# One load queue for the first group, spare rows cleared later, and the gate product between the 'up' tiles

## What was changed

Three edits. The twelve key loads of the first group's two halves are issued by SyncE, in the order of every other group, and ScalarE issues none and waits for no spare row; SyncE waits for a buffer's spare rows when it first loads that buffer, and stores the first group's maxima ahead of the loads of the second group's halves. GpSimd clears the spare rows of buffers 1 and 2 behind the local masks. The gate product of the MoE and VectorE's work on it stand behind the first two of the four 'up' tiles, and each up tile waits for its own half of the transposed rows.

```diff
@@ TensorE, after_f
-            pe_rows(pe, f_gt[:, :], f"{tag} gate", f"{tag} ht2", b, E8)
-            yield 0.8
             for j in range(UPS):
+                if j == UPS // 2:
+                    pe_rows(pe, f_gt[:, :], f"{tag} gate", f"{tag} ht2", b, E8)
+                    yield 0.8
                 bank = D_RING.fill(pe, f"{tag} up", wide=True, hold=1)
                 for u in range(2):
                     f = 2 * (j % (FB // 2)) + u
+                    A_RING.wait_drained(pe, f"{tag} ht2", j // (FB // 2) - CPB)
...
-        def load_half(eng, g, half, which):
+        def load_half(eng, g, half):
...
-                for w in which:
+                for w in range(2):
...
-        def load_first(eng, w):
-
-            for half in range(2):
-                eng.wait_ge(s_stored[half], STORES)
-                load_half(eng, groups[0], half, (w,))
@@ ScalarE
             yield from act_qkv(act, "a0", 0, a_bc, 0)
-            for i in range(BUFFERS):
-                act.wait_ge(s_spare[i], 2)
-            load_first(act, 1)
             yield from act_first_loop(act)
@@ VectorE, after_f: the statements on the gate bank (copy, eight
@@ maxima of 8, copy, subtract) move from before this loop into it
                 for j in range(UPS):
+                    if j == UPS // 2:
+                        yield 0
+                        bank = D_RING.take(dve, f"{tag} gate")
...
@@ SyncE
-            for i in range(BUFFERS):
-                sp.wait_ge(s_spare[i], 2)
...
             def load(g, half):
-                if g.n >= BUFFERS:
+                if g.n < BUFFERS:
+                    sp.wait_ge(s_spare[g.n], 2)
+                else:
...
-                load_half(sp, g, half, (0, 1))
+                load_half(sp, g, half)
...
             store(0, 0)
-            load_first(sp, 0)
+            load(groups[0], 0)
+            load(groups[0], 1)
+            rows(groups[0], 0)
             load(groups[1], 0)
-            rows(groups[0], 0)
+            rows(groups[0], 1)
             load(groups[1], 1)
-            rows(groups[0], 1)
             load(groups[2], 0)
             load(groups[2], 1)
@@ GpSimd
-            for i in range(1, BUFFERS):
-                clear_spare(g_, i)
-            for i in range(1, BUFFERS):
-                pool.wait_ge(s_spare[i], 2)
             link(keep(loc_n[:, :, 0:P], [[0, 2], [1, P]], -1, 0))
             by_half(loc_t[:, :, P:2 * P], [0, P], -1, 1)
             g_.memset(VALL[:, :, :, HD:HD + 1], 1.0).then_inc(s_local, 1)
+            for i in range(1, BUFFERS):
+                clear_spare(g_, i)
+                pool.wait_ge(s_spare[i], 2)
```

More of the change, by code:

```diff
@@ L1477, in after_f @@
                 yield from normalise(Z, f"m{n}{b}", b, True, False)
[L1478 to L1489, removed]
-                for j in range(UPS):
+                for j in range(UPS):
+                    if j == UPS // 2:
+                        yield 0
+                        bank = D_RING.take(dve, f"{tag} gate")
+                        v.tensor_copy(LG[:, at, :], bank[:, 0:TPB * E8].rearrange("p (t e) -> p t e", t=TPB)).then_inc(D_RING.empty, 1)
+                        dve.wait_ge(D_RING.empty, D_RING.taken)
+                        for t in range(b * TPB, (b + 1) * TPB):
+                            last = v.max(SR[:, t, :], LG[:, t, :])
+                        link(last)
+                        gs, gt = gsum[:, at], gtop[:, at, :]
+                        link(v.tensor_copy(gs, SR[:, at, 0]))
+                        v.tensor_tensor(SR[:, at, :], SR[:, at, :], gs[:, :, None].broadcast_to([P, TPB, E8]),
+                                        ALU.subtract).then_inc(s_gd, 1)
+                        D_RING.made.add(f"{tag} gd")
                     yield 0
```

## What the kernel has to compute

```python
x = x + attn_a(layernorm(x))   # 16 heads of 8, window 128, plus a path over 64 pooled tokens, gated
x = x + ffn(layernorm(x))      # stage F0
x = x + attn_b(layernorm(x))   # attention over channels, 16 heads of 64
x = x + ffn(layernorm(x))      # stage F1, same weights as F0

def ffn(x):                    # B, S, D = 2, 1024, 128; 16 heads of 8; ED = 512
    x = x + causal_attention(rmsnorm(x, n1_w)) @ o_w.T
    h = rmsnorm(x, n2_w)
    gp = softmax(h @ gate_w.T)                       # 8 experts
    ew = top2(gp); ew = ew / (sum(ew) + 1e-9)
    return x + (silu(h @ up_w.T) @ down_w.T) * sum(ew)
```

## Baseline

| | us |
|---|---|
| median of 3 runs | 993.31 (985.66 to 994.99) |
| the profiled execution | 993.89, span 992.1 |
| TensorE busy | 774.6 (78%) |
| VectorE busy | 678.6 (68%) |
| ScalarE busy | 470.3 (47%) |
| GpSimd busy | 198.8 (20%) |
| mean granted TensorE clock | 0.913 |
| chain that ended last, shares | PE 49%, DVE 35%, SPq 4%, ACT 4%, issue 4%, DMA 3%, ACTq 1% |

### Its profile

The page is one execution under the profiler, slowest core; times in us unless marked ns, Lnnn a source line. Parts: engine busy times, 40 slices in busy tenths (PEclk is TensorE's granted clock), DMA queues, the critical chain, the costliest instruction groups (busy, mean ns, idle before and its releaser), DMA issues.

```text
span 992.1 us, 17572 instructions
## 1 busy us (share of the span) xinstructions
PE 774.6 (78%) x7033; PEld 354.6 (36%) x7033; DVE 678.6 (68%) x1185; ACT 470.3 (47%) x600; POOL 198.8 (20%) x257
## 2 busy tenths in 40 slices
PE   4588899888677787788788785888888678887767
PEld 2244555443232222233433331434333224342235
DVE  7476674776587687777575775876767598678433
ACT  3235353345234466655344573443544645456731
POOL 7310600030010411122102060121121511202220
PEclk9699979999796899999987997999989999999988
DMA  2312511102210021010000013000000220000000
GB/s 65 112 48 65 169 33 35 33 18 77 53 33 17 17 81 33 22 30 18 17 1 2 1 39 99 25 17 18 1 2 1 85 61 23 11 18 3 22 1 22
DMA packets 45568, 35.39 MB, mean 36 GB/s; under 512 B 10760, under 2 KB 45232, under 8 KB 45360
## 3 DMA queue, kind: packets, MB, share of 16 engines
q1 hardware_dynamic: 43104, 33.34, 11.9%
q10 hardware_dynamic: 2384, 0.94, 0.4%
HBM read 23.37 MB, written 10.49 MB: 34 GB/s over the span
## 4 chain that ended last, share of the span: by engine, by line
PE 49%; DVE 35%; issue 4%; ACT 4%; SPq 4%; DMA 3%; ACTq 1%; POOL 0%; DVEq 0%
PE pv_bank L610 13%; DVE neg_max L1259 11%; DVE neg_max_low_keys L1259 8%; PE wide_bank L552 6%; PE wide_bank L580 5%; PE wide_bank L828 3%; PE wide_bank L844 3%; SPq L1002 3%; PE wide_bank L560 3%; PE wide_bank L643 3%; PE wide_bank L783 2%; PE wide_bank L587 2%; DVE stats L1277 2%; ACT probs L1042 2%; DVE qk_split L1311 1%
## 5 line engine op out<-in xcount | busy, mean ns | idle before, releaser
L1042 ACT ACTIVATE probs<-wide_bank 128x1024 f32<-128x1024 f32 (+2 forms) x392 | 361.1, 933 | 348.1 <-PE wide_bank L580 234.8
L1259 DVE TENSOR_REDUCE neg_max<-wide_bank 128x4 f32<-128x1024 f32 (+3 forms) x256 | 269.2, 1069 | 121.1 <-PE wide_bank L560 120.2
L610 PE MATMUL pv_bank<-probs,v_all 128*9 128x512 f32 (+3 forms) x2112 | 212.2, 488 | 3.2 <-ACT pv_t L1019 2.6
L580 PE MATMUL wide_bank<-q_rows,k_rows 64*128 64x512 bf16 (+3 forms) x1056 | 149.5, 328 | 79.3 <-DVE neg_max L1259 33.3
L552 PE MATMUL wide_bank<-k_rows,q_rows 62*128 62x256 bf16 (+3 forms) x1024 | 149.5, 334 | 64.6 <-DMA k_rows<-qk_parts 20.3
L1259 DVE TENSOR_REDUCE neg_max_low_keys<-wide_bank 128x2 f32<-128x1024 f32 x128 | 154.5, 1221 | 54.1 <-PE wide_bank L552 53.8
L1683 POOL TENSOR_SCALAR_AFFINE_SELECT probs<-probs 128x512 f32<-128x512 f32 x128 | 83.5, 655 | 526.2 <-ACT probs L1042 526.0
L552 PEld LDWEIGHTS wide_bank<-k_rows,q_rows 62*128 62x128 bf16 x1024 | 43.4, 97 | 226.2 <-issue 72.3
L580 PEld LDWEIGHTS wide_bank<-q_rows,k_rows 64*128 64x128 bf16 x1056 | 44.7, 97 | 164.5 <-DVE neg_max L1259 48.3
L610 PEld LDWEIGHTS pv_bank<-probs,v_all 128*9 128x9 f32 x2112 | 35.3, 90 | 75.5 <-issue 56.7
L560 PE MATMUL wide_bank<-causal_n,ident_by_half 64*128 64x128 bf16 (+2 forms) x768 | 57.3, 229 | 0.0
(11 more groups left out here) (244 smaller groups left out, 799.1 us busy)
## 6 DMA issues: line engine op xcount, KB each, us to landing
qk_parts<-qk_split SPq DMA_DIRECT2D x12, 768.0 KB, 3.8
q_rows<-qk_parts SPq DMA_DIRECT2D x96, 48.0 KB
k_rows<-qk_parts SPq DMA_DIRECT2D x92, 48.0 KB
q_rows<-qk_parts SPq DMA_DIRECT2D x96, 32.0 KB
k_rows<-qk_parts SPq DMA_DIRECT2D x92, 32.0 KB
q_rows<-qk_parts SPq DMA_DIRECT2D x96, 16.0 KB
q_rows<-neg_max_rows SPq DMA_DIRECT2D x96, 4.0 KB
b_qkv_w<-L_attn_b_w_qkv SPq DMA_DIRECT2D x1, 1536.0 KB, 6.2
```

Of the source, the lines that this page charges most:

```text
L580: mm = nc.tensor.matmul(bank[:, e, u * nq:(u + 1) * nq], KA[g.par][rows, i, kb * P:(kb + 1) * P], QA[g.par][rows, c, i, q0 - c * CH:q0 - c ...
L610: mm = nc.tensor.matmul(pv[j * VW:j * VW + HD + 1, at:at + nq], VALL[:, g.heads.start + j, kb, :], PR[:, j, own:own + nq], start=new, stop ...
L1042: nc.scalar.activation(dst, src, ACT.Exp, scale=HSCALE).then_inc(A_RING.empty, 1)
L1259: v.tensor_reduce(dst[:, :, pairs[0]:pairs[0] + ni, qb], src[:, :, :, 0:nk], AX.X, ALU.max, negate=True).then_inc(D_RING.empty, 1)
```

## Measured

The kernel now needs 1.4% more time.

The changed kernel took 1001.82 us (median of 4, 996.75 to 1006.46) against 991.07 us for the kernel before, now with one more run. The ratio is 1.0136 with a 95% interval of 1.0093 to 1.0178, so it is slower by about 1%. Timed again, 12 executions against 29 of the kernel before, it took 1002.43 us against 990.67, ratio 1.0089 (1.0047 to 1.0130). A ratio leaves disturbed (slow) executions out and the medians do not, so where the two differ the ratio counts. The predicted time was 992.5 us in a range of 986 to 998: the time lies above the range.

The account below looks back on a forecast made before the run. The prediction took SyncE's load queue to bound the front, whatever the engines gained. Its terms summed as 993.3 + 0.5 - 1 = about 993; it predicted 992.5 us, range 986 to 998.

Parts of the forecast that it names:

- The step that failed: In the three MoE passes inside loops: each should move under 1 us, either way.
- The way to slower that it did name: Weights land 1.5 us later; four passes lose about 2.5 us each as VectorE's gate work delays an up bank: 1004 us.
- The end: Last MoE pass, outside loops: swapping removes no idle time; gate product up to 1.7 us less if the clock rises earlier.
- The front: First 80 us: first max tile about 7 us earlier, given back by the feed-forward weights, met within -0.5 and +1.5 us.

Follow-up runs that it names:

- the wider product: The changed kernel with each gate product reading the gate weights eight times over, 64 columns instead of 8: 996.75 us, ratio 1.0097.
- the front alone: The changed kernel with the gate product and its VectorE work put back ahead of the up tiles: 990.56 us against 990.35, ratio 1.0019.

## Afterwards

### Why the prediction was wrong

**The main cause.** In the three MoE passes that run inside the attention loop, the gate product now stands where TensorE's clock falls. Behind the second up tile TensorE now has thin tiles and a wait of 2.01 us for VectorE to free an up bank; in the kernel before it waited 0.94 us there and went on with the third up tile at full clock. Between 0.8 and 2.1 us after the wait of 2.01 us the granted clock falls from 1.0 to 0.5 (from 2.4 to 1.2 GHz), and it stays there for some 10 us in the first of the three passes. Gate product and third up tile then take 3.58 + 3.76 us instead of 1.95 + 1.98, 3.4 us more, and the pass is 3.8 us longer. The three passes cost 3.8 + 2.7 + 3.7 = 10.2 us in the profile of the changed kernel. With only the gate product moved they cost 8.7 us. With the gate product one up tile earlier, and all else as in the changed kernel, they take 111.6 us instead of 123.1, and the kernel 987.3 us instead of 1002.4 on the same chip (ratios to the kernel before 0.9983, 0.9944 to 1.0022, and 1.0089, 1.0047 to 1.0130), which is no different from the kernel before (990.7). The Trainium skill ("TensorE: Matmul & The Clock Gate", section "HAM oscillation — how this bites in real kernels") describes a related pattern: a piece of about 2 us of matmul work, then a wait of 3 to 5 us for a DMA, and the next piece starts at half rate, again and again. The trace agrees that work behind a wait ran at half rate, but the wait was shorter, 2.01 us, and for VectorE.

**The balance.** +10.2 us in the three passes, -2.5 us at the end, and +2.3 us at ScalarE's last read of `pv_bank` for the first group (94.97 against 92.68; in all profiles with the new front it lies between 94.6 and 96.5, in those with the old one between 91.5 and 93.4): +10.0. The medians differ by 10.7 us (1001.82 - 991.07), and the ratios put the cost at 13.5 us (9.2 to 17.6) the first time and 8.8 us (4.7 to 12.9) the second. Between these places the profiles of one kernel differ among each other by several us. By the spans of the two profiles alone (994.9 and 992.1) the change cost 2.8 us, as the changed kernel's was 5.2 us quicker in the stretch of the third group alone (13.9 us against 19.1), which varies in every kernel: it is one execution of each. The two parts alone make 3.3 us (the gate product, ratio 1.0033) and 1.9 us (the front, ratio 1.0019); their intervals of some 4 us either way are too wide to say whether they make up the whole.

**The step that failed** was that "the three passes inside loops should move under 1 us each, either way". The prediction priced the move by the last pass alone, where no attention work stands between the up tiles, and took the clock there as a possible gain; the same argument, what TensorE did just before, was not put to the other three passes. There the product left a stretch at full clock (1.95 us before, in all three) for one where thin tiles and the product itself, and no up tile, follow the wait for the bank. The way to slower that it did name, VectorE's gate work freeing an up bank late at 2.5 us in each of four passes, has the wrong mechanism: the wait of 2.01 us stands ahead of the gate product and of VectorE's work on it, VectorE's and ScalarE's busy times in the passes stayed within 0.25 us, and TensorE's busy time grew by more (4.9, 3.3 and 4.3 us) than the passes did, so its waits shrank. That this way's 1004 us lies near the measured 1001.8 is luck. So the range, which ended at 998, was too narrow by a whole mechanism.

**The end: right in kind, undersized.** The forecast for the last pass, which stands behind the loop, was a gain of 0 to 1.7 us, from the gate product alone. It is 2.5 us: 1.85 instead of 3.55 us for the gate product, and 8.38 instead of 9.15 for the four up tiles. The clock came back 2.1 us after the first up tile began (971.9 to 974.0), where before it came back 7.5 us after the gate product began (966.5 to 974.0). In the two profiles with the gate product first it was low for 13.7 us around there, in the six others for 6.8 or 10.2. With only the gate product moved the end took 39.7 us, with the wider product 39.6, against 42.4 before; in the second profile of the changed kernel the gain is only 1.2 us (41.2), there with the clock low for 10.2 us.

**The front: right but for one size.** Forecast for the first 80 us: the first max tile some 7 us earlier, 2 to 4 us of that left at group 1's first tile near 52 us, and the feed-forward weights between 80 and 81.5 us, so that nothing is left of the lead. Measured: 6.6 us, 1.7 us left at 52.5, and 81.50. Twelve more loads stand ahead of the weights in SyncE's queue, at the 0.43 us each that the kernel before showed. In the five profiles with the new front the weights let TensorE go on between 81.2 and 83.1 us, in the three with the old one between 79.0 and 79.9, and with the front alone TensorE waited 8.39 us there. Alone the front took 990.6 us against 990.4 (ratio 1.0019, 0.9975 to 1.0063). The Trainium skill ("DMA: Bandwidth & Descriptors", section "Issuing engines are not separate DMA queues") says that a second issuing engine saves only its sequencer's time, usually small relative to the DMA itself. The trace agrees that issue time is what the split saved; here it was not small, 5.2 us for the twelve loads against 2.38 us for the landing of the weights, and SyncE's list was what TensorE waited for.

**What stays open.** That the place makes the clock fall is shown, why it does is not. The product's width is ruled out for this place: eight times the columns left it at 3.6 us, and in the first pass the clock was down before the product began. A wait of 2 us isn't enough by itself. The kernel before had one of 1.91 us with an up tile right behind it, at full clock, and early in each of these passes, in all eight profiles, TensorE waited 2.06 or 2.07 us for a reduction of VectorE; the clock fell within a microsecond behind 12 of these 24 waits and stayed up behind the other 12. Nor is a long wait needed. With the gate product behind one up tile the clock fell 0.7 to 0.9 us behind the product in the second and third pass, with either front, though TensorE had not waited for over 9 us; the next up tile then took 3.35 to 3.61 us instead of 1.98. Whether the eight columns count there was not tested. That behind the second up tile it takes the wait and the lack of a dense tile behind it together was argued from the timeline; no run took the wait away and left the product there. Nor was it settled what makes the stretch of the third group (118 to 137 us in the kernel before) vary: it took between 15.4 and 19.1 us with the old front and between 13.7 and 20.7 with the new.

### What to carry to other kernels

When a piece of work moves on TensorE, look in the timeline at what stands ahead of its new place in every stage where it runs, with the granted clock of that stretch, and not only at whether it fills idle time. A product that followed a wait of 2 us and thin tiles cost nearly twice its time, and so did the next one; one tile earlier the kernel was as fast as before the change. And where a queue's list ends in something that another engine waits for, every transfer put ahead of it costs its issue time there (0.43 us each here), whatever it gained at the head.

### What the runs showed of the hardware

- With a wait of 2.01 us and then only thin tiles the clock fell within 0.8 to 2.1 us, ahead of the next product or up to 0.6 us after it began, in all three passes inside loops of all four profiles with the gate product there (3.1 to 3.7 us each). In the other four profiles every gate product in these passes took 1.95 us.
- A wait of 2.07 us decides nothing alone: the same wait early in these passes was followed by a fall in 12 of 24 cases. And the clock also fell with no wait in the 9 us before, right behind the gate product, in four of six passes with it behind one up tile.
- The width of these products makes little difference to their time: at the lower level sixteen instructions of 8 columns took 3.58 us and of 64 columns 3.55 to 3.67, some of these begun just before the clock fell; at the higher one sixteen of 8 columns took 1.95 us, and sixteen of 128 columns 1.95 in the first batch's value projection and 2.02 to 2.06 in the second's.
- Executions of one and the same kernel differ by 1.8 to 2.1% (988.5 to 1009.0 us for the changed kernel, 980.5 to 998.5 for the kernel before), so a difference of 0.3% needed the trace and not the time to be explained.
